# First attention of a two-layer network: causal mask applied in VectorE's maxima, two copies moved to VectorE, and the order of a group laid out bank by bank

## The edit

The mask matmuls and the bfloat16 mask are gone. The maxima are now one `tensor_tensor_reduce` per row tile: it adds a row of mask (zeros, then the triangle) to the scores, negates, writes the result back over the scores in PSUM and keeps the minimum of it; the exponential then reads with a scale of -1. VectorE also takes over the third copy of the turned probabilities (256 columns) and the copy of the values out of the projection bank. The orders of TensorE, ScalarE and VectorE in a group are new, bank by bank, smallest bank first for most heads; the semaphores of scores, maxima, exponentials, turns and copies are now one for each bank. GpSimd splits the weights earlier in the group.

In the diff, lines that the new ones replace are left out; they stand in the kernel before.

```diff
 own_mask16 = sb("own_mask16", [P, PAIR], BF16)
-mask32 = sb("mask32", [P, P])
-own_mask32 = sb("own_mask32", [P, PAIR])
+mask_rows = sb("mask_rows", [P, T])
 own = sb("own", [P, PARTS])
 rest_rows = sb("rest_rows", [P, 2])
 head_rows = sb("head_rows", [P, HPG])
...
+    def score(i, h, c):
+        pe.wait_ge(k_t_ready, i + 1)
+        pe.wait_ge(q_t_ready, i * HEADS + h + 1)
+        after(pe, exped[c], i * HEADS + h)
+        tiles = SCORE_BANKS[c]
+        for t, col in tiles:
+            wide = max((t + 1) * P, NARROW)
+            for m in range(2):
+                mm = pe.matmul(s_bank[c][:, col:col + wide], q_t[:, h, t * P:(t + 1) * P], k_t[m][:, 0:wide],
+                               start=(m == 0 and (t, col) == tiles[0]), stop=(m == 1 and (t, col) == tiles[-1]))
+        mm.then_inc(scored[c], 1)
+    def turn(i, h, c):
+        for b in EXPS_FOR[c]:
+            pe.wait_ge(exped[b], i * HEADS + h + 1)
+        if h == HEADS - 1 and i < LAST:
+            if c == 0:
+                pe.wait_ge(k_t_ready, i + 2)
+            if c == 1:
+                pe.wait_ge(q_t_ready, (i + 1) * HEADS + 2)
+        after(pe, taken[c], i * HEADS + h)
+        for kt, col in TURN_BANKS[c]:
+            for t in range(kt, TT):
+                mm = pe.transpose(t_bank[c][:, col + (t - kt) * P:col + (t - kt + 1) * P],
+                                  probs[:, h % 2, PROB_AT[t] + kt * P:PROB_AT[t] + (kt + 1) * P], ident[:])
+        mm.then_inc(turned[c], 1)
...
     pe.wait_ge(consts_ready, 1)
+    for n in range(3):
+        turn_qk(0, n)
+    for c in (2, 0, 1):
+        score(0, 0, c)
     for i in range(G0):
+        def beside(t):
+            if i < LAST:
+                project(i + 1, t)
+            else:
+                put_out(0, AT_SLOT[t], AT_SLOT[t + 1])
         if i:
             pv(i - 1, 1)
+        score(i, 1, 2)
+        beside(0)
+        turn(i, 0, 0)
+        score(i, 1, 1)
+        turn(i, 0, 2)
+        score(i, 1, 0)
+        beside(1)
+        score(i, 2, 2)
+        turn(i, 0, 1)
+        score(i, 2, 1)
+        turn(i, 1, 0)
+        beside(2)
+        score(i, 2, 0)
+        turn(i, 1, 1)
+        score(i, 3, 2)
+        beside(3)
+        score(i, 3, 1)
+        turn(i, 1, 2)
+        turn(i, 2, 0)
+        score(i, 3, 0)
+        turn(i, 2, 1)
+        spread_rinv(i, 0)
+        turn(i, 2, 2)
         if i < LAST:
+            for n in range(3):
+                turn_qk(i + 1, n)
+        pv(i, 0)
+        if i == LAST:
+            put_out(1, 0, EARLY)
+        turn(i, 3, 0)
         if i < LAST:
+            score(i + 1, 0, 2)
+        turn(i, 3, 1)
         if i < LAST:
...
+            spread_rinv(i, 1)
+        turn(i, 3, 2)
         if i < LAST:
+            score(i + 1, 0, 0)
+            score(i + 1, 0, 1)
     spread_rinv(LAST, 1)
...
+    def exp(i, h, c):
+        for b in range(CHUNKS):
+            after(act, turned[b], i * HEADS + h - 1)
+        act.wait_ge(maxed[c], i * HEADS + h + 1)
+        for t, col in SCORE_BANKS[c]:
+            w, s = (t + 1) * P, STAT_AT[t]
+            e = act.activation(probs[:, h % 2, PROB_AT[t]:PROB_AT[t] + w], s_bank[c][:, col:col + w],
+                               ACT.Exp, bias=nmax[:, h % 2, s:s + 1], scale=-1.0, accum_out=rowsum[:, h, s:s + 1])
+        e.then_inc(exped[c], 1)
+    def take_turned(i, h, c):
+        after(act, pv_done, (i - 1) * 2 + h // 2 + 1)
+        act.wait_ge(turned[c], i * HEADS + h + 1)
+        act.copy(probs_t[:, h, 512 * c:512 * (c + 1)], t_bank[c][:]).then_inc(taken[c], 1)
...
     for n in range(3):
         round_qk(0, n)
     round_weights(1)
+    exp(0, 0, 2)
     for i in range(G0):
+        exp(i, 0, 0)
+        if i + 2 < G0:
+            round_weights(i + 2)
+        exp(i, 0, 1)
         if i:
+            round_ug(i - 1)
+        take_turned(i, 0, 0)
+        exp(i, 1, 2)
+        exp(i, 1, 1)
+        exp(i, 1, 0)
+        take_turned(i, 0, 1)
+        exp(i, 2, 2)
+        exp(i, 2, 1)
+        take_turned(i, 1, 0)
+        exp(i, 2, 0)
+        take_turned(i, 1, 1)
+        exp(i, 3, 2)
+        take_turned(i, 2, 0)
+        take_turned(i, 2, 1)
+        take_spread(i, 0)
         if i < LAST:
             round_qk(i + 1, 0)
             round_qk(i + 1, 1)
+        exp(i, 3, 1)
+        exp(i, 3, 0)
         if i < LAST:
             round_qk(i + 1, 2)
+        take_turned(i, 3, 0)
+        take_turned(i, 3, 1)
+        if i < LAST:
+            take_spread(i, 1)
+            exp(i + 1, 0, 2)
+    round_ug(LAST)
     take_spread(LAST, 1)
     act.wait_ge(small_ready, 1)
...
         dve.wait_ge(projected, i * TT + t + 1)
         after(dve, qk_ready, i * TT + t - 1)
+        after(dve, v_ready, (i - 1) * TT + t + 1)
...
         dve.tensor_tensor(by_cos, src, cos, ALU.mult)
         dve.tensor_tensor(by_sin[:, :, 0:hd], src[:, :, hd:DH], sin_lo, ALU.mult)
+        dve.tensor_tensor(by_sin[:, :, hd:DH], src[:, :, 0:hd], sin_hi, ALU.mult).then_inc(rotated, 1)
+        dve.tensor_copy(v_next[:, t, :], project_bank(i, t)[:, QK_COLS:COLS]).then_inc(v_read, 1)
+    def maxima(i, h, c):
+        dve.wait_ge(scored[c], i * HEADS + h + 1)
+        for t, col in SCORE_BANKS[c]:
+            s = STAT_AT[t]
+            at = s_bank[c][:, col:col + (t + 1) * P]
+            m = dve.tensor_tensor_reduce(at, at, mask_rows[:, T - (t + 1) * P:], -1.0, -MASKED, ALU.add, ALU.min,
+                                         nmax[:, h % 2, s:s + 1])
+        m.then_inc(maxed[c], 1)
     def invert(i, n):
         pair = slice(2 * n, 2 * n + 2)
+        for c in range(CHUNKS):
+            dve.wait_ge(exped[c], i * HEADS + 2 * n + 2)
         dve.reciprocal(rinv[:, pair, :], rowsum[:, pair, :]).then_inc(inverted, 1)
+    def take_turned(i, h):
+        after(dve, pv_done, (i - 1) * 2 + h // 2 + 1)
+        dve.wait_ge(turned[2], i * HEADS + h + 1)
+        dve.tensor_copy(probs_t[:, h, 1024:PROBS], t_bank[2][:, 0:TURN_WIDTH[2]]).then_inc(taken[2], 1)
...
     dve.memset(half[:], -0.5)
+    dve.memset(mask_rows[:, 0:T - P], 0.0)
     dve.wait_ge(w_in[0], 16)
     dve.tensor_copy(w_qkv[0][:, 0], w_raw[:, 0]).then_inc(w_rounded, 1)
...
...
+    dve.tensor_copy(own_mask16[:], own_mask32).then_inc(consts_ready, 1)
     dve.wait_ge(rope_in, 16)
     for t in range(TT):
         take_qk(0, t)
     for n in range(2):
         rest_qk(0, n)
+    maxima(0, 0, 2)
+    maxima(0, 0, 0)
     for i in range(G0):
+        maxima(i, 0, 1)
         rest_qk(i, 2)
+        maxima(i, 1, 2)
         if i < LAST:
             take_qk(i + 1, 0)
+        maxima(i, 1, 1)
+        maxima(i, 1, 0)
+        take_turned(i, 0)
+        if i < LAST:
+            take_qk(i + 1, 1)
+        maxima(i, 2, 2)
+        maxima(i, 2, 1)
+        invert(i, 0)
+        if i < LAST:
+            take_qk(i + 1, 2)
+        maxima(i, 2, 0)
+        maxima(i, 3, 2)
+        if i < LAST:
+            take_qk(i + 1, 3)
         if i:
             take_pv(i - 1, 1)
+        take_turned(i, 1)
+        maxima(i, 3, 1)
+        take_turned(i, 2)
+        maxima(i, 3, 0)
         if i < LAST:
             rest_qk(i + 1, 0)
             rest_qk(i + 1, 1)
         invert(i, 1)
         take_pv(i, 0)
         if i < LAST:
+            maxima(i + 1, 0, 2)
+        take_turned(i, 3)
+        if i < LAST:
+            maxima(i + 1, 0, 0)
     take_pv(LAST, 1)
...
     for i in range(G0):
         place_v(i)
+        if i + 2 < G0:
+            rest_weights(i + 2)
         if i < LAST:
             for t in range(2):
                 add_rotated(i + 1, t)
...
         if i < LAST:
             for t in range(2, TT):
                 add_rotated(i + 1, t)
+        if i:
+            rest_ug(i - 1)
         if 2 <= i < 6:
             step, *which = prepare[2 * (i - 2)]
             step(*which)
         widen(i, 1)
         if 2 <= i < 6:
             step, *which = prepare[2 * (i - 2) + 1]
             step(*which)
```

More of the change, by code:

```diff
@@ L52 @@
 TURN_WIDTH = [512, 512, 256]
+EXPS_FOR = [(0, 1, 2), (0, 1, 2), (0, 1)]
 TURN_AT = {0: 0, 1: 512, 3: 896, 2: 1024}
@@ L56 @@
 COLS = QK_COLS + DH
-STACKS = 1 + HEADS
 CHUNKS = len(SCORE_BANKS)
-NT = CHUNKS * HEADS
 KEYS = [PARTS * (s + 1) * P for s in range(OWN)]
@@ L242, in build @@
             x_raw = o_t[:, 0:KC, :]
+            own_mask32 = spread[:, 0:PAIR]
             UG_STEP, UG_RING = 512, 2
@@ L263, in build @@
             w_rounded, w_split = asem("w_rounded"), asem("w_split")
[L264 to L267, removed]
+            projected, rotated, v_read, qk_ready, v_ready = (
+                asem(n) for n in ("projected", "rotated", "v_read", "qk_ready", "v_ready"))
+            qk_turned = [asem(f"qk_turned{n}") for n in range(3)]
+            k_rounded, k_t_ready, q_rounded, q_t_ready = (asem(n) for n in ("k_rounded", "k_t_ready", "q_rounded", "q_t_ready"))
+            scored, maxed, exped = ([asem(f"{n}{c}") for c in range(CHUNKS)] for n in ("scored", "maxed", "exped"))
+            inverted = asem("inverted")
```

(163 more changed lines are left out.)

25 lines of the change are left out of this document (removed).

## What the kernel has to compute

```python
# x: (4, 512, 256); 32 query heads, 8 key/value heads of 64: one group = 1 key/value head + 4 query heads
def _L0_attn_ref(x, Wq, Wkv, Wo):
    q = (x @ Wq).reshape(B, T, HQ, DH).transpose(0, 2, 1, 3)
    ...
    q = q * cos + _rotate_half(q) * sin
    k = k * cos + _rotate_half(k) * sin
    scores = jnp.einsum('bhqd,bhkd->bhqk', q, k) * scale
    causal = jnp.triu(jnp.ones((T, T), bool), 1)
    scores = jnp.where(causal, -jnp.inf, scores)
    attn = jax.nn.softmax(scores.astype(jnp.float32), axis=-1).astype(x.dtype)
    out = jnp.einsum('bhqk,bhkd->bhqd', attn, v)
    out = out.transpose(0, 2, 1, 3).reshape(B, T, HQ * DH)
    return out @ Wo

x = _layernorm(x + _L0_attn_ref(...), axis=-1)
x = _layernorm(x + _L0_ffn_ref(...), axis=-1)
x = _layernorm(x + _L1_attn_ref(...), axis=-1)
x = _layernorm(x + _L1_ffn_ref(...), axis=-1)
```

## Baseline

| | before |
|---|---|
| time, median of 3 runs (lowest to highest) | 386.73 us (385.11 to 387.72) |
| the profiled execution: its own time; span of its slowest core | 386.06 us; 384.3 us |
| TensorE matmul busy over the span | 342.4 us (89%) |
| TensorE weight load busy | 276.2 us (72%) |
| VectorE busy | 216.0 us (56%) |
| ScalarE busy | 222.2 us (58%) |
| GpSimd busy | 163.7 us (43%) |
| mask matmuls of the first attention (line 360) | 24.3 us busy, 96 of them |

### Profiler output for the unedited kernel

The page is one execution under the profiler, slowest core; times in us unless marked ns, Lnnn a source line. Parts: engine busy times, 40 slices in busy tenths (PEclk is TensorE's granted clock), DMA queues, the critical chain, the costliest instruction groups (busy, mean ns, idle before and its releaser), DMA issues. The chain is left out here.

```text
span 384.3 us, 6690 instructions; the slowest of 8 cores (378.9 to 384.3 us)
## 1 busy us (share of the span) xinstructions
PE 342.4 (89%) x2353; PEld 276.2 (72%) x2354; DVE 216.0 (56%) x513; ACT 222.2 (58%) x612; POOL 163.7 (43%) x207
## 2 busy tenths in 40 slices
PE   1688989999899998999999999899968999887994
PEld 1567768667686676867778778677867777656993
DVE  2556656756567566575653113355376677623785
ACT  2066877968779687796885310374523588701330
POOL 1623326247467374683402200028853786401332
PEclk9959999999999999999999999999999999998999
DMA  7109610200200000010000000300233013000000
GB/s 207 67 0 272 239 41 2 70 2 2 68 3 27 3 25 4 0 30 2 28 2 1 2 0 2 138 0 7 104 111 136 30 55 111 3 0 2 0 3 27
DMA packets 6512, 17.49 MB, mean 46 GB/s; under 512 B 1488, under 2 KB 2128, under 8 KB 6096
## 3 DMA queue, kind: packets, MB, share of 16 engines
q1 hardware_dynamic: 6480, 17.07, 13.5%
HBM read 16.81 MB, written 0.26 MB: 44 GB/s over the span
## 5 line engine op out<-in xcount | busy, mean ns | idle before, releaser
L515 ACT ACTIVATE a_probs<-bank,a_nmax 128x512 f32<-128x512 f32 (+3 forms) x128 | 67.0, 536 | 4.8 <-DVE a_nmax L602 4.0
L602 DVE TENSOR_REDUCE a_nmax<-bank 128x1 f32<-128x512 f32 (+3 forms) x128 | 55.3, 481 | 23.7 <-PE bank L360 22.9
L356 PE MATMUL bank<-a_k_t,a_q_t 128*128 128x256 f32 (+2 forms) x256 | 62.6, 362 | 3.2 <-DVE a_q_t L625 3.2
L319 PE MATMUL bank<-a_w_qkv,x_t 128*128 128x384 f32 x192 | 43.2, 365 | 15.8 <-DVE a_w_qkv L632 8.3
L526 ACT COPY a_probs_t<-bank 128x512 f32<-128x512 f32 (+1 forms) x96 | 45.0, 528 | 12.7 <-PE bank L373 12.1
L319 PEld LDWEIGHTS bank<-a_w_qkv,x_t 128*128 128x128 f32 x192 | 34.4, 201 | 18.0 <-issue 15.1
L356 PEld LDWEIGHTS bank<-a_k_t,a_q_t 128*128 128x128 f32 x256 | 38.8, 198 | 6.1 <-issue 4.6
L373 PE MATMUL bank<-ident,a_probs 128*128 128x128 f32 x320 | 42.9, 273 | 0.0
L699 POOL TENSOR_TENSOR a_qk<-a_q_cos,a_q_sin 128x320 f32<-128x320 f32 x32 | 27.8, 870 | 35.2 <-DVE a_q_sin L595 35.2
L392 PE MATMUL bank<-a_probs_t,a_v 128*64 128x512 f32 (+3 forms) x256 | 38.0, 438 | 0.4
L373 PEld LDWEIGHTS bank<-ident,a_probs 128*128 128x128 f32 x320 | 35.6, 141 | 0.5
(11 more groups left out here) (161 smaller groups left out, 667.7 us busy)
## 6 DMA issues: line engine op xcount, KB each, us to landing
a_w_raw<-in_w_qkv SPq DMA_DIRECT2D x8, 384.0 KB, 3.8
a_w_raw<-in_w_experts SPq DMA_DIRECT2D x5, 512.0 KB, 4.4
a_ug_raw<-in_w_ug SPq DMA_DIRECT2D x8, 256.0 KB, 2.9
a_w_out<-in_w_o SPq DMA_DIRECT2D x1, 2048.0 KB, 13.5
f_a_raw<-in_w_experts SPq DMA_DIRECT2D x4, 512.0 KB, 3.8
down<-in_w_dp SPq DMA_DIRECT2D x1, 1024.0 KB, 7.8
f_a_raw<-in_w_qk SPq DMA_DIRECT2D x1, 1024.0 KB, 4.8
a_o_t<-in_x_cols SPq DMA_DIRECT2D x1, 512.0 KB, 4.5
```

The source lines that it names most:

```text
L319: mm = pe.matmul(project_bank(i, t)[:, 0:COLS], x_t[s][:, kc, t * P:(t + 1) * P], w_qkv[m][:, i % RING, kc, :], start=(s, m, kc) == (*TERM ...
L356: pe.matmul(s_bank[c][:, col:col + wide], q_t[:, h, t * P:(t + 1) * P], k_t[m][:, 0:wide], start=(m == 0 and (t, col) == tiles[0]), stop=F ...
L515: e = act.activation(probs[:, h % 2, PROB_AT[t]:PROB_AT[t] + w], s_bank[c][:, col:col + w], ACT.Exp, bias=nmax[:, h % 2, s:s + 1], accum_o ...
L602: m = dve.tensor_reduce(nmax[:, h % 2, s:s + 1], s_bank[c][:, col:col + (t + 1) * P], AX, ALU.max, negate=True)
```

## A guess before measuring

TensorE was taken to bound the first attention's groups; 1.0 us (mask) plus 0.4 (waits) less 0.2 (longer maxima) gave 1.2 us a group, 8.4 us over seven: 386.7 - 8.4 = 378.3 us, range 370 to 388 in 8 of 10 cases.

## Timing with the edit

Faster: a run takes 5.3% less time than it did.

The changed kernel took 367.29 us (median) against 386.20 us before; the ratio is 0.9466, 95% interval 0.9428 to 0.9504. Two of the five executions after, 373.4 and 373.9 us, were in the chip's slower state and count in that median but not in the ratio, so the gain is taken from the ratio: 20.6 us (0.0534 of 386.20), where 8.4 us had been forecast.

The account below looks back on a forecast made before the run.

Parts of the forecast that it names:

- the term for TensorE's waits: TensorE in a first-attention group: about 1.3 us idle, a third recovered by bank-by-bank handover and earlier values, 0.4 us.
- TensorE sets the pace: First-attention groups of 24.2 us: TensorE busy 18.93 of 20 us, ScalarE 15.20, VectorE 11.68.
- The mask's term: TensorE in a group: 12 mask matmuls leave, each taken as 0.08 us with weight loading, saving about 1.0 us.
- longer maxima: VectorE: 16 maxima also writing PSUM grow by 0.3 to 1 us a group; 0.2 us charged ahead of the exponentials.
- The copies: Four third turned copies and four small value copies add about 2.3 us to VectorE; ScalarE loses about as much.
- VectorE: Its work in a group goes from about 14 to about 17.5 us of 23, staying under TensorE.
- The way to a slower kernel: New maximum costs 1.0 us per 512 tile; VectorE over 20 us holds TensorE, group 1 us longer, 394 us; no separate chance.
- the start and the later stages: The kernel outside the seven full groups: expected to stay as it is, no time gained or lost.

## Looking back

### Why the forecast fell short of the gain

**Main cause of the outcome.** The kernel became 20.6 us faster because TensorE stopped waiting in the groups of the first attention: a group fell from 24.21 to 21.09 us, and TensorE's busy time rose from 112.9 to 119.9 of 120 us. One of these waits shows how. Before, the projection of a row tile stood right behind the products with the values, and it had to wait for ScalarE to copy the previous tile's values, which waited for GpSimd to move the last group's, which waited for these same products; TensorE started it 3.22 us after the products. In the new order scores and the first projection stand behind the products, and the next block starts after 2.30 us. This takes the new order and the moved copies together. With the new order (and the semaphores for each bank and GpSimd's new order, which go with it) undone the kernel took 383.8 us (0.9933 of before), with the copies alone put back on ScalarE 380.0 us (0.9824), with the mask alone put back on TensorE 372.0 us (0.9612); the full change has 0.9466. So given the rest, the order is worth 18 us, the copies 14 us and the mask 5.6 us, each to within about 2 us by the intervals of the ratios. That adds up to far more than 20.6 us, as the mask and the copies pay little without the new order (in the old order 0.9996 of the time with the mask moved, 0.9933 with mask and copies). The new order without the mask and the copies moved was not run.

**The step that failed** is the term for TensorE's waits: the forecast read 1.07 us idle in 20, took 1.3 us a group, and let the new order recover a third of it, 0.4 us. What was recovered is 24.21 - 21.09 less 0.98 for the mask, 2.1 us a group, five times as much. That TensorE sets the pace and that the change is faster was right; the size of this term was not. Two errors are in it:

- The amount was read too small. The row of windows counts a matmul as busy until its modelled end, so a stop hides behind the end of the last one. By the distances between starts, the group before holds 0.92 us at the products with the values (3.22 against 2.30), 0.6 at the ten turns of the last head (1.60 against 1.02), 0.3 at eight turns (1.11 against about 0.8, an estimate between six turns at 0.58 and ten at 1.02) and 0.38 at the turns of q and k (1.78 against the 1.40 of the changed kernel): 2.2 us, where the idle columns show 1.35. The Trainium skill, "Trainium Kernel Development and Optimization", Performance Expectations, says that matmul busy time is a bad metric for the distance to the roofline, since matmuls are pipelined. This trace agrees that it misleads: behind 18.93 of 20 us busy, two fifths of the waits were hidden.
- The share was guessed. Nothing in the rows said a third; each wait had a name, and one of them can be priced alone. With two buffers for the copied values and order, mask and copies left as they were, the old kernel took 380.4 us (0.9869 of before), a group 0.90 us shorter: the chain of products, GpSimd's move, ScalarE's copy and the next projection was worth 5 us by itself. The other 1.3 us of waits is read from the distances in the trace; no run took these away one by one, so what each is worth alone is not shown.

**The mask's term** (1.0 us a group for 12 matmuls of 0.08 us, with 0.2 us taken off again for longer maxima, 0.8 in all) was right where TensorE is full: putting the mask back into the changed kernel costs 0.98 us a group, with the maxima counted in. No run parts the two. But it was argued from TensorE's share alone, as if it held in any order. With the mask moved and the order kept, the time was 385.4 us, ratio 0.9996: TensorE arrived earlier at points that others hold. Its idle time before the scores that wait for ScalarE's exponential grew from 0.35 to 0.72 us, while the distance from the group's first scores to these stayed at 3.36 and 3.37 us. ScalarE had four roundings ahead of that exponential.

**The copies** were counted as work that leaves ScalarE and comes to VectorE, about even, with the note that TensorE's projection no longer waits for ScalarE. That was the right link with the wrong size. Moved back in the new order, they cost 2.03 us a group: 0.59 for the third turned copy alone, and 1.44 more for the values. In the old order moving them brought only 0.22 us a group (24.09 to 23.87). With the copies moved back in the new order, a value copy of 0.2 us lay 0.83 us behind two exponentials, with TensorE's next projection waiting for the bank; in the changed kernel VectorE starts it right behind its own last reading of the bank. Another place for the copy in ScalarE's order was not tried.

**VectorE** came out near the forecast. It was expected at about 17.5 us a group; 102.4 of 120 us is 18.0 of 21.09. The start of that sum was low, as it was read from one stretch of 20 us (14 us a group; over 120 us it was 15.4). The masked maximum of 512 columns took 701 ns against 675 for the plain one, and with only the mask moved VectorE's busy time rose from 15.4 to 16.2 us a group, 0.8 us, inside the 0.3 to 1 us expected. The way to a slower kernel, a maximum of 1.0 us, did not come about. That the start and the later stages stay as they are held too: 194.7 us from the last group to the end, 195.5 before.

### What to carry to other kernels

When one engine is near full, measure its waits by the distance between the starts of like blocks, the best against the worst, not by the idle column. Here that gave 2.2 us a group, and order and copies brought 2.1. Work taken from the fullest engine brought nothing here where that engine then arrived early at points that others hold, so look at those points before counting it. A short copy that frees a bank is better placed right behind the last other reading of the bank than behind long work of another engine; but while its own buffer is held, as in the old order, moving it does not help: TensorE still stood 1.01 us behind it.

### What the runs showed of the hardware

VectorE's add, negate and minimum in one instruction came out as two in the trace, the main one and an accumulator read of 137 ns. With only the mask moved, the four of a head took 1.93 us from the first start to the next instruction (69.76 to 71.69), where the four plain maxima of the kernel before took 1.70 us (95.38 to 97.08). The Trainium skill, "VectorE: DVE Perf Modes", Two Vector instructions with no wait between them, says that an operation that also writes out its accumulator is two instructions, and the trace agrees. The read overlaps the next tile's work (both start at 70.37), so less than its 137 ns is added: the masked maximum with its read costs 0.06 us a tile more than the plain one.

A bfloat16 mask matmul shows 0.23 to 0.28 us busy in the rows of a group and costs far less: put back into the changed kernel, where TensorE is full, 12 of them make a group 0.98 us longer, 0.08 us each.
